# Reading back the parts of q before the parts of k are stored, in a fused attention kernel

### What does this kernel compute?

```python
normed = _adaln(x, cond, w_adaln1, b_adaln1)
q = (normed @ wq.T + bq).reshape(B, L, NH, HD)      # 16 heads of 16
k = (normed @ wk.T + bk).reshape(B, L, NH, HD)
v = (normed @ wv.T + bv).reshape(B, L, NH, HD)
scores = jnp.einsum('blhd,bmhd->bhlm', q, k) / scale
attn = jax.nn.softmax(jnp.where(mask, -jnp.inf, scores), axis=-1)
x = x + jnp.einsum('bhlm,bmhd->blhd', attn, v).reshape(B, L, D) @ wo.T + bo
x = x + gelu(_adaln(x, cond, w_adaln2, b_adaln2) @ w1.T + b1) @ w2.T + b2
...                                                  # graph attention over x
```

### Which lines change?

SyncE no longer issues both stores first. It stores q's parts, writes the mask row, waits for q's store, issues the QS reads, and only then waits for the low part of k and stores k's parts. On TensorE the wait for `rest_done` moves ahead of the matmuls that are issued only in the first batch (`keep_warm`).

```diff
                 if a is not None:
                     parts_out(low_q, qp, q_scr, q_out)
-                    parts_out(low_k, kp, k_scr, k_out)
                     if b is None:
                         sp.wait_ge(mask_out, 16)
                     else:
...
                                  ).then_inc(k_stack, 16)
                     sp.wait_ge(q_out, 16 * (a + 1))
                     stack(QS, Q_RUNS, q_scr, q_stack)
+                    parts_out(low_k, kp, k_scr, k_out)
                     sp.wait_ge(k_out, 16 * (a + 1))
                     stack(KS, K_RUNS, k_scr, k_stack)
...
                         if j == 0:
                             pe.wait_ge(q_stack, 16 * len(Q_RUNS) * (a + 1))
+                            pe.wait_ge(rest_done, 2 * ND * (a + 1))
                             if b is None:
                                 pe.wait_ge(quest_done, 1)
                                 keep_warm(9, bk[0])
                             pe.wait_ge(k_stack, 16 * (len(K_RUNS) + 1) * (a + 1))
-                            pe.wait_ge(rest_done, 2 * ND * (a + 1))
```

### Where does the old version spend its time?

One profiled execution on the slowest core, in us unless ns is written; L12 is line 12 of the kernel. 1 busy time (PEld: TensorE's weight loads), 2 busy tenths in 40 slices (PEclk: granted clock), 3 DMA queues, 4 the chain that ended last, 5 costly groups with the idle time before them and its releaser, 6 DMA issues.

```text
span 476.8 us, 10536 instructions
## 1 busy us (share of the span) xinstructions
PE 418.1 (88%) x3684; PEld 357.5 (75%) x3684; DVE 374.2 (78%) x793; ACT 240.0 (50%) x474; POOL 181.1 (38%) x193
## 2 busy tenths in 40 slices
PE   3738997999889997999799997999799997989995
PEld 3626696868877787869787787779786887669884
DVE  5738765888968887888978888889888886977564
ACT  2406635375635556375626655565536562565323
POOL 8401214233640545244531446054523353044514
PEclk9959997999989998999989999999989998999998
DMA  7891335012710435012801344032700271020000
GB/s 262 308 238 41 128 75 93 2 47 83 159 32 4 127 80 109 1 45 82 187 1 30 96 109 79 1 109 67 138 1 23 82 148 42 15 60 1 24 1 22
DMA packets 27769, 37.55 MB, mean 79 GB/s; under 512 B 2640, under 2 KB 24672, under 8 KB 25952
## 3 DMA queue, kind: packets, MB, share of 16 engines
q1 hardware_dynamic: 27744, 37.22, 30.8%
HBM read 28.68 MB, written 8.40 MB: 78 GB/s over the span
## 4 chain that ended last, share of the span: by engine, by line
PE 42%; issue 17%; DMA 13%; DVE 11%; POOL 9%; SPq 5%; ACT 2%; POOLq 1%; DVEq 0%
PE bk L1142 10%; DMA KS<-k_scratch 10%; PE bk L1027 7%; PE bk L1077 6%; PE bk L1018 4%; POOL s L483 3%; SPq L348 3%; PE bk L1104 3%; PE bk L1036 3%; PE bk L1176 3%; DVE qp L772 2%; PE bk L1052 2%; POOL x L476 2%; POOL acc L472 1%; POOL kp L497 1%
## 5 line engine op out<-in xcount | busy, mean ns | idle before, releaser
L752 DVE TENSOR_REDUCE mx<-bk 128x2 f32<-128x512 f32 x128 | 84.0, 684 | 34.8 <-PE bk L1077 34.5
L621 ACT ACTIVATE PT<-bk 128x512 f32<-128x512 f32 x128 | 71.8, 595 | 29.3 <-PE bk L1104 29.0
L1077 PE MATMUL bk<-KS,QS 97*128 97x256 bf16 x256 | 53.0, 298 | 19.0 <-DMA KS<-k_scratch 12.0
L458 POOL TENSOR_TENSOR adj_i<-adj_i,edge 128x880 f32<-128x880 f32 x8 | 15.4, 1919 | 101.4 <-DVE cnt L789 101.4
L1104 PE MATMUL bk<-QS,KS 99*128 99x256 bf16 x256 | 47.2, 276 | 1.0 <-DMA QS<-mxp 0.6
L483 POOL TENSOR_TENSOR s<-s,mx 128x320 f32<-128x320 f32 x32 | 23.3, 728 | 48.1 <-DVE mx L914 48.1
L1077 PEld LDWEIGHTS bk<-KS,QS 97*128 97x128 bf16 x256 | 18.4, 104 | 28.2 <-issue 18.3
L438 POOL TENSOR_TENSOR hT_lo_part<-hT_lo_part_f,cw 128x512 fp32r<-128x512 f32 x24 | 31.9, 1328 | 17.4 <-DVE cw L814 17.2
L530 ACT ACTIVATE hT_lo_part_f<-bk,col 128x256 f32<-128x256 f32 x64 | 26.8, 472 | 17.9 <-PE bk L1027 17.3
L1176 PE MATMUL bk<-PT,VS 128*32 128x256 f32 x512 | 32.6, 384 | 0.2 <-ACT PT L621 0.2
L1052 PE MATMUL bk<-qkvw_hi 128*128 128x256 f32 x136 | 24.8, 319 | 8.9 <-DMA QS<-q_scratch 8.9
(11 more groups left out here) (157 smaller groups left out, 1143.1 us busy)
## 6 DMA issues: line engine op xcount, KB each, us to landing
adj_i<-in_adj SPq DMA_DIRECT2D x8, 440.0 KB, 3.4
q_scratch<-qp SPq DMA_DIRECT2D x8, 384.0 KB, 3.9
k_scratch<-kp SPq DMA_DIRECT2D x8, 384.0 KB, 2.5
QS<-q_scratch SPq DMA_DIRECT2D x8, 384.0 KB, 4.8
KS<-k_scratch SPq DMA_DIRECT2D x24, 128.0 KB, 6.9
KS<-k_scratch SPq DMA_DIRECT2D x8, 384.0 KB, 7.9
xt<-in_x SPq DMA_DIRECT2D x8, 256.0 KB, 3.1
QS<-q_scratch SPq DMA_DIRECT2D x8, 256.0 KB, 5.9
```

The costliest lines, as they stand in the source:

```text
L621: nc.scalar.activation(PT[:, n % PT_HEADS].rearrange("p t q -> p (t q)"), ST_BK[n % 2][:], ACT.Exp, scale=SCALE).then_inc(exp_done, 1)
L752: nc.vector.tensor_reduce(mx[:, t, n:n + 2], S_BK[j % 2][:].rearrange("p (h q) -> p h q", h=2), AX_X, ALU.max).then_inc(max_done, 1)
L1077: last = mm(S_BK[j % 2][:, i * L:(i + 1) * L], QS[0:SCORE_K, n + i, t * P:(t + 1) * P], KS[0:SCORE_K, n + i, :], start=True, stop=True)
```

### How fast was the old version?

| what | value |
|---|---|
| time, median of 3 runs | 470.95 us (470.38 to 474.27) |
| span of the profiled execution, its own time | 476.8 us |
| PE (TensorE), busy | 418.1 us, 88% |
| DVE (VectorE), busy | 374.2 us, 78% |
| ACT / POOL, busy | 240.0 us, 50% / 181.1 us, 38% |
| store of k's parts, 384 KB, issue to landing | 2.5 us |
| store of q's parts, 384 KB, issue to landing | 3.9 us (issued at 267.71 in the batch shown) |
| QS read, 384 KB / 256 KB, issue to landing | 4.8 / 5.9 us |
| KS reads, 128 KB / 384 KB, issue to landing | 6.9 / 7.9 us |

### What was expected?

It took TensorE's waits for the KS reads as the limit, with VectorE's maxima taking part back: 7 x 1.5 = 10.5 us gained, less 2 us in the first batch, net about 8.5 us, giving 462.5 us, range 458.5 to 467.0.

### Faster or slower?

The edit saved 3.2% of the run time.

The kernel after takes 457.74 us (median of 4 runs, 457.58 to 460.88), the kernel before 472.61 us (4 runs, 470.38 to 478.50); the ratio is 0.9679, 95% interval 0.9611 to 0.9747. The ratio leaves out runs that took over 1.5% longer than the fastest of their kernel. The profiled run of before, whose span is 476.8 us, is among its longest, so the 20.9 us between the two spans (476.8 and 455.9) are more than a typical difference.

What follows compares the result with a forecast made beforehand.

Steps and rivals of the forecast that it cites:

- the seven waits of TensorE for the KS reads: TensorE before the first scores (L1077), every batch but the first: about 17 us, roughly 2.4 us each, should vanish.
- The forecast's 5 us for the reads alone: KS reads moving alone: 768 KB should take about 5 us, landing near 287, ahead of 289.5 when TensorE asks.
- The give-back to VectorE: VectorE is busy with the MLP until 291.41, then idles 0.91 + 0.59 us; only about 1.5 us a batch come back.
- The second batch: One of the seven batches after the first, taken at about 1.5 us back like each of them.
- the batch that the forecast read: The batch shown: TensorE waits 2.29 us for the KS reads; VectorE idles 1.5 us up to the third maximum.
- The first batch: k's store waits behind the QS reads, issued about 3 us later (23.8 in place of 20.84); 2 us taken off.
- The half clock that the forecast named: First batch: TensorE idle and at half clock while k's store waits, within the 2 us taken off.
- TensorE's clock: Named only for the first batch, at half clock; no term for it in the seven later batches.

### Why the forecast had the direction and not the size

- **The main cause, as forecast: the seven waits of TensorE for the KS reads are gone.** The forecast said that k's parts came late into `KS` because the reads of q's parts into `QS` moved at the same time, and that alone they would land before TensorE asks. Before, the QS and KS reads were issued back to back, 1.5 MB in all, and the KS reads landed 6.9 to 7.9 us after issue; alone they land in 3.5 to 4.7 us, though they are issued only 0.26 us earlier in relation to k's store. TensorE's waits of 1.9 to 3.4 us per batch vanished. With the QS reads issued a second time at the old place, KS took 6.4 to 7.7 us again and the kernel 474.89 us, the time of before, some 3 us of it from the first batch. The Trainium skill states in "DMA: Bandwidth & Descriptors", section "Queues, rings and completion order", that the transfers of one issuing engine share one ring on each DMA engine and are consumed in ring order; the landing times agree. Whether the KS bytes stood behind the QS bytes or shared the DMA engines with them, no run tells apart. The forecast's 5 us for the reads alone was short: from the first issue (269.00 us) to the last landing they took 6.1 us in one batch, still 1.6 us ahead of the scores (276.73).
- **The give-back to VectorE, as forecast.** VectorE, which takes the maxima of the scores, is busy with the MLP until shortly after TensorE wants to go on, so of a wait of 2.3 us only about 1.5 were to come back in a batch. Against the kernel before with TensorE kept busy through its wait by 17 unused matmuls (no fall of the clock), the six batches from the third on are 1.3 to 1.95 us shorter, 1.53 on average. Holding TensorE by 0.57 us after the change cost nothing clear (458.16 against 457.74 us); holding it by 2.1 us cost 10.1 us, 1.44 per batch.
- **The second batch was mis-sized.** It was counted as 1.5 us like the others. Its wait was 3.41 us, and VectorE idled 2.30 us ahead of its first maximum there, where the batch that the forecast read has 0.91; it gave 2.9 us in the same comparison. Sizing seven batches by one in the middle lost 1.4 us.
- **The first batch: the size fits, in part by luck.** 2 us were taken off without a sum behind them. SyncE's transfer of the first maxima is 1.95 us late. k's store goes out at 23.20 us, not 20.84, and shares the DMA engines with the QS reads; the KS reads follow at 29.42, not 23.84, and the first scores start at 35.73, not 34.02. The half clock that the forecast named lasts there until 40.3 us, against 37.5 before.
- **The step that failed: TensorE's clock was taken as the same on both sides in the later batches.** The forecast added up waits only, seven times 1.5 us less the first batch's 2, and put the clock at nothing. In the trace before, the granted clock fell to half after or in the wait of six of the seven later batches, for about 3 us in five of them and nearly 7 us in the second batch; the one batch that the forecast read closely (from 289 us) was the one without a fall. With the wait kept, but filled with 17 unused matmuls, the clock stayed at 1.00 through the scores and the kernel took 468.87 us, by the ratio 0.76% (about 3.6 us) less than before. The change removes the idling and so the falls. The trace before had shown it: a mean of 338 ns for matmuls of L1142 whose shortest took 275, and 52.6 to 53.1 us from one batch's maxima to the next beside one of 51.46. The Trainium skill describes the pattern in "TensorE: Matmul & The Clock Gate", section "HAM oscillation — how this bites in real kernels", for a kernel with waits of about 3 to 5 us: a wait for a transfer in each tile makes the clock fall in each. Here most waits were shorter and it still happened in six of seven batches, with 0.50 granted from 345 to 348 us in one of them.
- **The sum.** Of the 14.9 us between the medians, about 3.6 are the clock (1.8 to 5.3) and 11 the wait. Between the traces of the kernel kept warm and of the kernel after, the wait shows as 12.1 us in seven batches less 2.2 us in the first, about 10 us; the forecast had 10.5 less 2.0. From the 470.95 us that the forecast started from, 13.2 us came where 8.5 were forecast. The second batch's 1.4 us and the clock's 3.6 cover the missing 4.7 us; how they split is known no better than the clock's interval. The clock's 3.6 us alone would have put the time at 458.9 us, just inside the range, and the second batch's 1.4 us take it below.

### What carries over to other kernels?

When two transfers feed one consumer and one of them could go earlier, look at what moves beside the late one: here its bytes waited for others' bytes, not for its issue. A wait of TensorE cost here its own length less what VectorE behind it took back, and in six of seven batches a stretch at half clock besides; read the granted clock behind every instance of the wait before one of them is taken as typical. Where the wait cannot be removed, unused matmuls in it can bring back the clock's part, as 17 of them did here (about 3.6 us).

### What did the runs show of the hardware that was not expected?

The fall of the clock is not regular. After a wait of 2.29 us in one batch of the kernel before there was none, after 1.87 and 2.37 us in others there was; in the kernel with QS read twice one followed a wait of 1.35 us and none a wait of 2.39 us. In the middle batches a fall costs 1.2 to 1.6 us (52.63 to 53.09 us from maxima to maxima with one, 51.46 without). The kernel before scatters over 13 us (468.58 to 481.85 in 25 runs), the same kernel with the wait filled by 17 matmuls over 4.3 us (466.69 to 470.96 in 10), and in the 25 runs the longest time has the lowest mean granted clock, 0.953 against 0.977 in the shortest. What decides between falling and not falling was not tried.
